# A gated delta-rule layer on one core: the solve of a pair set beside the next pair's substitution, scores in two PSUM homes, and the v convolution split over ScalarE and GpSimd

**Profile.** The page is one execution under the profiler, slowest core; times in us unless marked ns, Lnnn a source line. Parts: engine busy times, 40 slices in busy tenths (PEclk is TensorE's granted clock), DMA queues, the critical chain, the costliest instruction groups (busy, mean ns, idle before and its releaser), DMA issues.

```text
span 257.7 us, 5506 instructions
## 1 busy us (share of the span) xinstructions
PE 196.8 (76%) x2304; PEld 148.6 (58%) x2304; DVE 155.4 (60%) x340; ACT 80.9 (31%) x156; POOL 65.9 (26%) x70
## 2 busy tenths in 40 slices
PE   8999867896799959079998743799790699998050
PEld 4776546364587836067885422599550599896030
DVE  0215887998966653986659098935709824022864
ACT  2009974033652334035430533320022020030632
POOL 7000016400002540800164053003606200062732
PEclk9999999559599998757999795559568555599855
DMA  6999000000000000000000000000000000000002
GB/s 182 301 307 340 3 0 3 0 1 4 0 3 3 3 3 0 0 1 3 3 3 3 0 0 0 0 3 6 0 3 3 0 3 3 3 0 0 0 0 94
DMA packets 7023, 8.23 MB, mean 32 GB/s; under 512 B 1439, under 2 KB 5487, under 8 KB 6999
## 3 DMA queue, kind: packets, MB, share of 16 engines
q1 hardware_dynamic: 6373, 7.78, 9.7%
q10 hardware_dynamic: 626, 0.10, 0.2%
HBM read 7.27 MB, written 0.61 MB: 31 GB/s over the span
## 4 chain that ended last, share of the span: by engine, by line
PE 52%; DVE 30%; issue 8%; ACT 5%; POOL 3%; DVEq 1%; POOLq 0%; ACTq 0%
PE PY L1126 13%; PE PA L1015 10%; DVE conv L628 9%; PE PA L1024 6%; PE PS L1110 5%; PE PS L1069 4%; DVE tri L746 4%; DVE tmp L741 3%; PE PR L1145 3%; PE PA L995 3%; PE PS L995 2%; DVE xg L687 2%; PE PR L1078 2%; DVE osum L783 2%; PE PR L1087 1%
## 5 line engine op out<-in xcount | busy, mean ns | idle before, releaser
L628 DVE SCALAR_TENSOR_TENSOR conv<-xp,tap_sb,conv 128x592 f32<-128x592 f32 x60 | 53.8, 899 | 7.8 <-ACT conv L434 6.8
L339 POOL TENSOR_TENSOR Xd<-E,cst 104x320 f32<-104x320 f32 x8 | 8.9, 1115 | 110.3 <-DVE E L680 110.3
L775 DVE TENSOR_TENSOR y<-R,PY 104x512 f32<-104x512 f32 x24 | 16.5, 686 | 27.3 <-PE PY L1126 27.3
L1126 PE MATMUL PY<-y,ZP 40*40 40x64 f32 x768 | 30.4, 247 | 0.0
L449 ACT ACTIVATE KQ<-conv 128x592 f32<-128x592 f32 x16 | 11.3, 707 | 60.5 <-DVE conv L628 60.4
L1126 PEld LDWEIGHTS PY<-y,ZP 40*40 40x40 f32 x768 | 28.2, 136 | 3.0 <-issue 2.6
L355 POOL TENSOR_TENSOR onrm<-omean,mhalf_c 104x8 f32<-104x8 f32 x8 | 14.2, 1774 | 53.4 <-DVE omean L786 53.4
L1015 PE MATMUL PA<-hT,wk_sb 128*128 128x296 f32 x64 | 23.6, 526 | 1.9 <-ACT xp L425 1.4
L425 ACT ACTIVATE xp<-PA 128x296 f32<-128x296 f32 x40 | 15.3, 414 | 26.5 <-PE PA L1015 26.5
L1135 PE MATMUL PA<-cst,ogn 104*128 104x104 f32 x32 | 5.8, 352 | 22.2 <-ACT xp L425 14.5
L1015 PEld LDWEIGHTS PA<-hT,wk_sb 128*128 128x128 f32 x64 | 14.9, 243 | 9.1 <-issue 6.9
(11 more groups left out here) (144 smaller groups left out, 328.1 us busy)
## 6 DMA issues: line engine op xcount, KB each, us to landing
x_sb<-xT SPq DMA_DIRECT2D x12, 144.0 KB, 3.4
wk_sb<-wk SPq DMA_DIRECT2D x4, 256.0 KB, 6.9
wq_sb<-wq SPq DMA_DIRECT2D x4, 256.0 KB, 7.0
wlin_sb<-wlin SPq DMA_DIRECT2D x6, 128.0 KB, 3.4
wv_sb<-wv SPq DMA_DIRECT2D x4, 128.0 KB, 6.9
wg_sb<-wg SPq DMA_DIRECT2D x4, 128.0 KB, 6.8
wo_sb<-wo SPq DMA_DIRECT2D x1, 512.0 KB, 6.7
out_rows<-res SPq DMA_DIRECT2D x1, 384.0 KB, 2.6
```

The source lines that it names most:

```text
L628: dve.scalar_tensor_tensor(y_c, xp[c][:, j:j + NSEQ * TP].rearrange("p (n t) -> p n t", t=TP)[:, :, 0:T], tap_sb[:, i:i + 1], y_c, ALU.mul ...
L775: dve.tensor_tensor(y[h][:, :, :], R[:, :, h, :], PY[0:ROWS, h, :].rearrange("p (n v) -> p n v", v=VD), ALU.subtract).then_inc(y_made, 1)
L1126: mm = pe.matmul(PY[r, h, n * VD:(n + 1) * VD], ZP[h][r, n, at:at + TP], y[h][r, n, :] if j else R[r, n, h, :], start=True, stop=True)
```

**Starting point.**

| what | value |
|---|---|
| median of 3 runs | 259.45 us (259.29 to 260.57) |
| profiled execution, its own time | 259.83 us |
| span of its trace | 257.7 us |
| mean granted TensorE clock | 0.779 |
| busy: TensorE, VectorE, ScalarE, GpSimd | 196.8, 155.4, 80.9, 65.9 us |

**Task.**

```
q, k = silu(causal_conv4(x @ Wq)), silu(causal_conv4(x @ Wk));  q, k = l2norm(q), l2norm(k)
v = silu(causal_conv4(x @ Wv))
step: state = a_t * (state - b_t * (state k_t) k_t^T) + b_t * v_t k_t^T;  o_t = state q_t
out = o * rsqrt(mean(o*o) + eps) * o_norm_w * silu(x @ Wg);  x1 = hidden + out @ Wo
```

**Modification.**

- The loop of periods now starts at u = -1 on all four engines, and what was the prologue of pair 0 becomes that period. VectorE's conversion of alpha (`split_alpha`) stands ahead of the first substitution in place of behind it.
- In period u all of `spread_alpha`, `scores` and `decayed` for v come first, then `zp` of u, then `v_trans` and `rhs` of u (in the period of its own solve, in place of one earlier), then `replicate` for v, and then the eight solves of u on TensorE stand beside the nine rounds of the substitution of v on VectorE: a `y_round` follows the rounds m = 8 to 3. Output work (`o_norm`, `o_scale`, `o_trans`, `gated`) of pair u moves to period u + 1.
- `scores` and `zp` of head 0 stay in `PS`; those of head 1 go to `PY`, where the solves write. `scores(1, v)` and, in the last period, `zp(1, u)` wait for `copy_o` of the pair before. `E` and `kn` become double.
- The three taps of v leave VectorE. ScalarE makes three products (`v_products`, tiles `vpart`), and GpSimd adds them (`v_sums`) between `own_block(1, v)` and the scaling of the output.
- `proj_done` and `xp_copied` become one semaphore for each c, so that the projections can stand in another order: `project(3, w)` and `gates(u)` are issued in halves between the solves, and v is projected a period later, `project(4, v)`, at the end of a period.
- In the last period, parts of `attn_out` for pairs 0 and 1 stand between the solves, then pair 2, then pair 3 alone.

Of the reordered loops the lines that stand in the new order are shown; the removed ones are those of the functions above.

```diff
+            def v_sums(u):
+                gp.wait_ge(conv0_made[4], u + 1)
+                for j in range(1, KS):
+                    gp.wait_ge(vpart_made, 3 * u + j)
+                    if j > 1:
+                        gp.wait_ge(conv_tap[4], 3 * u + j - 1)
+                    gp.tensor_tensor(conv[4][:, :], conv[4][:, :], vpart[j - 1][:, :], ALU.add).then_inc(conv_tap[4], 1)
...
+            for u in range(-1, NPAIR):
                 v = u + 1
                 if v < NPAIR:
                     own_block(0, v)
                     own_block(1, v)
+                if u >= 0:
+                    v_sums(u)
+                if u > 0:
+                    for h in range(2):
+                        o_scale(h, u - 1)
+                        o_normed(h, u - 1)
+                if v < NPAIR:
+                    k_norm(v)
                     off_diagonal(0, v)
                     off_diagonal(1, v)
...
+            def v_products(w):
+                for j in range(1, KS):
+                    if w > 0:
+                        act.wait_ge(conv_tap[4], 3 * (w - 1) + j)
+                    i = (w * NC + 4) * KS + j
+                    act.activation(vpart[j - 1][:, :].rearrange("p (n t) -> p n t", t=T),
+                                   xp[4][:, j:j + NSEQ * TP].rearrange("p (n t) -> p n t", t=TP)[:, :, 0:T], ACT.Copy,
+                                   scale=tap_sb[:, i:i + 1]).then_inc(vpart_made, 1)
...
+                else:
+                    if w < NPAIR:
+                        copy_xp(0, w)
+                        tap0(0, w)
+                    if w < NPAIR:
+                        copy_xp(1, w)
+                    for h in range(2):
+                        copy_zp(h, 0, u)
+                        copy_zp(h, 1, u)
+                    if w < NPAIR:
+                        tap0(1, w)
+                    silu(4, u)
+                if w < NPAIR:
...
+                    silu(2, w)
+                if u >= 0:
+                    gate(u)
+                if v < NPAIR:
+                    copy_xp(4, v)
+                    tap0(4, v)
+                    v_products(v)
+                if u >= 0:
+                    copy_o(0, u)
+                    copy_o(1, u)
                 if w < NPAIR:
                     silu(3, w)
                     square_q(1, w)
...
+            for u in range(-1, NPAIR):
                 v, w = u + 1, u + 2
+                front, back, ahead = v < NPAIR, u >= 0, w < NPAIR
+                if front:
                     scan(0, v)
                     scan(1, v)
+                if front:
                     decayed(0, v)
+                if front:
                     decayed(1, v)
+                if u > 0:
+                    o_norm(0, u - 1)
+                    o_norm(1, u - 1)
+                if ahead:
+                    tap(0, 1, w)
+                    tap(0, 2, w)
+                if front:
                     block_scales(v)
                     scaled_block(v)
                     spread(0, v)
                     spread(1, v)
                     sub_start(v)
+                if back:
+                    rhs(0, u)
+                    rhs(1, u)
+                if ahead:
+                    tap(0, 3, w)
+                    tap(1, 1, w)
+                if u == -1:
+                    split_alpha()
+                if u == NPAIR - 1:
+                    out_weights()
+                    ffn_weights()
+                if front:
+                    q_norm(v)
+                for m in range(BL - 1, 0, -1):
+                    if front:
                         sub_product(m, v)
+                    if ahead and m == 9: tap(1, 2, w)
+                    if ahead and m == 7: tap(1, 3, w)
+                    if ahead and m in (5, 4, 3): tap(2, 6 - m, w)
+                    if front:
                         sub_difference(m, v)
+                    if back and m in (8, 7, 6, 5, 4, 3):
+                        y_round(m % 2, (8 - m) // 2, u)
+                    if u > 0 and m == 7:
+                        gated(u - 1)
+                if front:
                     sub_end(v)
                     expand(0, v)
                     expand(1, v)
+                if ahead:
                     taps(3, w)
+            o_norm(0, NPAIR - 1)
+            o_norm(1, NPAIR - 1)
+            gated(NPAIR - 1)
...
-                if h == 1:
-                    pe.wait_ge(e_made, 2 * v + 1)
-                elif v > 0:
-                    pe.wait_ge(zp_copied, 4 * v)
+                if h == 0 and v > 1:
+                    pe.wait_ge(zp_copied, 4 * (v - 2) + 2)
+                if h == 1 and v > 1:
+                    pe.wait_ge(osb_made, 2 * (v - 1))
...
+                if u + 1 < NPAIR:
+                    pe.wait_ge(e_made, 2 * (u + 1) + h + 1)
+                elif h == 1:
+                    pe.wait_ge(osb_made, 2 * u)
                 for half in range(2):
-                    if h == 0:
-                        pe.wait_ge(e_made, 2 * u + 2)
-                    else:
-                        pe.wait_ge(zp_copied, 4 * u + half + 1)
...
-                    pe.wait_ge(zp_copied, 4 * u + 2 * h + 2)
+                    pe.wait_ge(zp_copied, 4 * u + 4)
...
+            for u in range(-1, NPAIR):
...
+                    scores(0, v)
+                if ahead:
                     project(0, w)
+                if front:
+                    scores(1, v)
+                if ahead:
                     project(1, w)
+                if back:
+                    zp(0, u)
+                    zp(1, u)
+                if front:
                     q_norm(0, v)
                     q_norm(1, v)
+                if back:
+                    v_trans(u)
+                if ahead:
+                    project(2, w)
+                if front:
                     replicate(0, v)
                     replicate(1, v)
+                if u == NPAIR - 1:
                     pe.wait_ge(wo_ready, 1)
+                for j in range(NB):
+                    for h in range(2):
+                        if back:
+                            solve(h, j, u)
+                    if u > 0 and j == 0:
+                        o_trans(u - 1)
+                    if ahead and j in (1, 2):
+                        project(3, w, (j - 1,))
+                    if back and j in (2, 3):
+                        gates(u, (j - 2,))
+                    if u == NPAIR - 1 and j < NB - 1:
+                        attn_out(j, range(u - 1))
+                if front:
+                    project(4, v)
+                if u == NPAIR - 1:
+                    attn_out(3, range(u - 1))
+                    attn_out(4, range(u - 1))
+                    pe.wait_ge(ot_made, u)
                     for n in range(NT):
+                        attn_out(n, (u - 1,))
+            o_trans(NPAIR - 1)
```

More of the change, by code:

```diff
@@ L127, in vit_layer @@
         conv = [sb(f"conv{c}", [P, NTOK]) for c in range(NC)]
+        vpart = [sb(f"vpart{j}", [P, NTOK]) for j in range(1, KS)]
         KQ = [sb(f"KQ{h}", [P, NSEQ, 2, TP]) for h in range(2)]
@@ L142, in vit_layer @@
         cs = sb("cs", [ROWS, 2 * NCP])
-        kn = sb("kn", [ROWS, 2 * NCP])
+        kn = [sb(f"kn{p}", [ROWS, 2 * NCP]) for p in range(2)]
         eq = sb("eq", [ROWS, 2, 2, NCP])
@@ L222, in vit_layer @@
         parts_step = sem("parts_step")
[L223 to L224 removed]
+        proj_done = [sem(f"proj_done{c}") for c in range(NC)]
+        xp_copied = [sem(f"xp_copied{c}") for c in range(NC)]
         gate_done = sem("gate_done")
@@ L1007, in _, with project @@
             w_of = ((wk_sb, wk_loaded, 0), (wq_sb, wq_loaded, 0), (wk_sb, wk_loaded, 1), (wq_sb, wq_loaded, 1), (wv_sb, wv_loaded, 0))
-            def project(c, w):
+            def project(c, w, halves=(0, 1)):
                 wt, landed, h = w_of[c]
                 pe.wait_ge(landed[w], 16)
-                for half in range(2):
-                    take(half, xp_copied, 10 * w + 2 * c + half + 1)
+                for half in halves:
+                    take(half, xp_copied[c], 2 * w + half + 1)
                     for k in range(DC):
@@ L1016, in project, with gates @@
                                        hT[:, k, half * HTOK:(half + 1) * HTOK], start=(k == 0), stop=(k == DC - 1))
-                    mm.then_inc(proj_done, 1)
-            def gates(p):
+                    mm.then_inc(proj_done[c], 1)
+            def gates(p, halves=(0, 1)):
                 pe.wait_ge(wg_loaded[p], 16)
-                for half in range(2):
+                for half in halves:
                     take(half, gate_silu, 2 * p + half + 1)
@@ L1158, in _ @@
             pe.wait_ge(alpha_act, 5)
-            spread_alpha(0, 0)
-            spread_alpha(1, 0)
-            project(4, 0)
-            scores(0, 0)
-            project(0, 1)
-            scores(1, 0)
-            project(1, 1)
-            q_norm(0, 0)
-            q_norm(1, 0)
-            v_trans(0)
-            replicate(0, 0)
```

(14 more changed lines are left out.)

192 lines of the change are left out of this document (34 added, 158 removed).

**Forecast.** No engine is full: solve (TensorE leads) and substitution (VectorE leads) stand one after the other. Laid side by side, the stretches sum 61 + 38 + 42 + 33 + 42 + 23 = 239, plus 2.1 gives 241 us, range 226 to 256.

**Outcome.** The kernel now needs 3.1% less time.

The changed kernel takes 251.24 us (median of 4 runs, 250.23 to 253.07) against 259.37 for the kernel before on the same chip. The ratio is 0.9691, with an interval of 0.9621 to 0.9761. So it is 8.1 us or 3% faster. The forecast was 241 us, 18.4 us faster, in a range of 226 to 256. Direction and range hold; of the 18.4 us that were forecast, 8.1 came. Ratios leave out runs more than 1.5% above the fastest of their kernel, while medians are of all runs.

What follows compares the result with a forecast made beforehand.

Steps and rivals of the forecast that it cites:

- The overlap of solve and substitution: Loop of a period: TensorE's solves beside VectorE's rounds, VectorE leading; 13.1 us plus 1.0 for GpSimd's masks in period 1.
- The head: Period start up to the second `decayed`: ScalarE's queue lets `scores(1, v)` start at 9.3 us, `decayed` done at 11.4.
- is free at 3.3: After the ninth round TensorE has only half the gates (1.1) and the v projection (2.2), ending at 3.3 us.
- The adds on GpSimd: Middle of a period, up to the first read of `replicate`'s result: adds of 1.2 us each block two taps, 1.4 us.
- The saving on VectorE: Three v taps leave VectorE, saving 2.5 us a period.
- Period 2: Stretch u = 2, without a third pair: between 30 and 35 us depending on TensorE's clock, taken as 33.
- Turn: Behind the ready block: `rhs` 0.6, project(2) 2.2 and `replicate` 1.8 us on the path, plus 3.2 for half speed.
- Tail: Closing stretch after the last `o_trans`: 23.1 us, as before, since it was not touched.
- B: Rival: the clock stays up and the charges for 1.2 GHz fall away; 226 us, chance 0.16.
- D: Rival: TensorE at 1.2 GHz through the loops, y rounds wait, +8 us in each of three periods; 274 us, chance 0.10.
- C: Rival: clock low in about half of each loop and head, +5 us in each of three loops; 256 us, chance 0.17.
- A: The forecast's own sum over all stretches: 241 us, between 232 and 249, chance 0.52.

Runs made afterwards that it cites:

- Experiment 10: Changed kernel with ScalarE reordered: output copies and silu of head 1's q ahead of v's copy, first tap and products, products last; 246.64 us, 0.954.
- Experiment 1: Changed kernel with the three GpSimd adds cut from 592 to 16 elements, v's convolution left incomplete; 246.21 us, 0.951.
- Experiment 2: Changed kernel with v's three taps back on VectorE between the two `decayed`, no products or adds; 245.36 us, 0.947.
- experiment 11: Changed kernel with v taps back, both `o_norm` ahead of the second `decayed`, `replicate` ahead of `project(2, w)`, and ScalarE's copies and silu before v's copy; 230.31 us, 0.888.
- experiment 3: Changed kernel with `replicate` moved ahead of `project(2, w)` on TensorE; 248.97 us, 0.963.
- experiment 4: Changed kernel with unread filler matmuls before `scores(1, 3)`, after each solve of pair 2 and between the two `zp` of pair 3; 254.12 us, 0.982.
- experiment 5: Changed kernel with the solves of pair 2 doing only 4 of 8 columns, half that pair's output left out; 247.19 us, 0.953.
- 7: Changed kernel with both `o_norm` moved ahead of the second `decayed`; median 250.60 us in two groups, ratio 0.958 from the lower two runs.
- 8: Changed kernel with v taps back on VectorE, both `o_norm` ahead of the second `decayed`, and `replicate` ahead of `project(2, w)`; 236.77 us, 0.914.
- 9: Changed kernel with v taps back behind the second `decayed`, `replicate` ahead of `project(2, w)`, and ScalarE's output copies and silu before v's copy; 240.40 us, 0.928.

**Why the prediction was right and wrong.**

**The overlap of solve and substitution: right.** The loop of period 1 was forecast at 14.1 us and took 11.6, with hardly a wait for TensorE in it, and period 0 took 35.2 for 38. The 1.0 us charged for GpSimd's masks beside it did not come, because they are done at 125.8, before the loop starts at 128.2; where the other 1.5 us of period 1 lies was not taken apart. For period 0 the forecast names a start at 1.2 GHz and adds nothing for it.

**The head: wrong by 2.0, 2.4 and 3.0 us in three periods.** The step that failed is "is free at 3.3". The list of TensorE ends a period with the last solve, half of the gates and the v projection, and the last solve was taken as finished when the ninth round is. In period 1 it starts 0.05 us after the ninth round does (95.68, 1.98 us long), so the v projection ends at 5.2 and not at 3.3; in periods 2 and 3 it ends at 4.6 and 6.2. The chain behind it was priced right: 5.9 us from there to `scores(1)`, and 5.96 measured (100.85 to 106.81). In period 2 the same scores then run at 1.2 GHz, 2.36 us for 1.31. In period 3 the second `zp`, forecast at 8.6 behind the ninth round, starts at 11.6 (190.85), 3.0 us late, and that covers the 2.3 us by which the stretch is longer (by its own terms the forecast was 42.7 and entered as 42). Experiment 10 shows that the scores wait for ScalarE's queue, and through it for the v projection: without moving TensorE's work, ScalarE's order alone gives 4.6 us.

**The adds on GpSimd: mis-sized.** The forecast charged 1.4 us of blocking in the middle. Against the same operations undisturbed (0.17 for `omean`, 1.57 for two taps) the adds cost VectorE 1.56 + 0.78 + 1.17 = 3.5 us in period 1, and the `ogn` behind them, which the forecast had at no price there, 0.53 on `n` and 0.84 on `spr` (0.18 and 0.53 undisturbed), together 4.9 in place of 1.4. The turn behind it was 1.1 us shorter than forecast (6.65 for 7.8), and the two make the 2.4 us by which the middle is longer. Two things were missed. An add takes 1.53 us and not 1.2, inside the bounds of 1.04 and 1.7 that the forecast gave: `ogn`, from which the 1.2 was scaled, reads 512 elements and a broadcast. And not only taps wait, but small operations too, for as long as the rest of the add and not for their own size. Experiment 1 gives the adds 3.6, 1.2 and 2.7 us of middle in periods 1, 2 and 0, and 5.0 of the time, and the operations beside them are short without them.
The Trainium skill ("SBUF — State Buffer", section on the two separate sides) has the port pair that both engines share as an exclusive lock for a whole instruction. The forecast worked out 3.6 us a period by that rule and set it aside for the 1.4 from rows. The trace, with 3.5, and experiment 1, with 3.6 in period 1, agree with the rule. That the sums agree so closely is in part luck: three adds take 4.6 us and not 3.6, and a reduction that does not wait, 0.67 us, fills a part of them.

**The saving on VectorE: none.** The 2.5 us of three taps was booked as saved. Experiment 2 puts the taps back into VectorE's wait for the scores, where in period 1 they cost 0.4 us; only in period 0, which lacks that wait, do they cost their whole length. On balance the part of v costs 5.9 us. Without it the change gives 14 us, 5.3%.

**Period 2: 33 forecast, 39.4 measured.** The loops of both ends were priced well: 12.8 us at 1.2 GHz, where the changed kernel has 13.3, and 9.5 at 2.4 GHz, where experiment 11 has 8.95. (Its 30.25 us for the whole period is no check of the 30, since that kernel has other edits besides.) The low-clock end of 35 was 0.8 too high by the forecast's own terms: 42.3 - 10.4 still holds a loop of 10.5, and 3.3 was added as if it were 9.5, so that the table has 34.2. Taking 33 was a hedge between two states, of which one happens: 1.2 us. The rest is the longer head (2.4), a longer middle (2.3, of which experiment 1 gives 1.2 to the adds) and loop (0.5).

**Turn: on the path, but mis-sized.** Half speed for the projection and `replicate` was charged with 3.2 us. In the changed kernel only the projection is slow (4.01 us for 2.26), while `replicate` behind it takes 1.83, so 1.8 us came. That the two stand on the path is shown by experiment 3, 2.3 us by the time.

**Tail: 24.9 for 23.1.** It was taken as untouched. But the last `attn_out` has 3.47 us at 1.2 GHz, where the kernel before had 1.99 (at 236.17). In front of it TensorE now idles 2.70 us before `o_trans(3)`, and before it did not, since the parts of the other pairs ran there. The rest of the 1.8 us is not placed, and that the idle time brings the lower clock is read from the two traces and was not tried.

Of the rivals, B (clock up, 226) did not come true, nor did D: the y operations of periods 0 and 1 wait once, for 1.27 us, and those of period 2 at most 0.66 us each. C (256) is nearer to the time than A (241), but not for its reason: the clock is not low in half of each loop, but from the second scores of period 2 (150.3) almost to its end, and in period 1 the loop ran below its forecast. Of the signs of being wrong, one showed: adds of over 1.5 us. A wait ahead of the second `decayed` was among the signs of being right, and came at 4.66 us; what the forecast had wrong was how late its end lies.

What remains open is what brings the clock back. The first solves of period 2 ran at 0.50 in the changed kernel and in experiments 1 to 5 and 7 to 10, and at the upper level in 11 alone, though TensorE idles 4.03 us in that kernel's head too. It does so one place earlier, before the second `zp`; in experiments 2, 4, 5, 9 and 10 the second `zp` still ran at the upper level, and the solves at the lower one behind an idle stretch of 3.2 to 5.0 us that lies between. The level also differs between executions of the same instructions: up to the loop of period 2 experiment 5 has the lists of the changed kernel, and its two `zp` took 1.63 and 1.27 us there for 2.36 and 2.35. Experiment 11 against 8, which differ only in ScalarE's order, shows what the clock is worth in that period (36.0 against 30.25 us), not what decides it. One of the four runs of 11 took 238.42 us, with a mean granted clock of 0.821 where the others have 0.846 to 0.853; no trace shows in which stretch it fell.

**What to carry to other kernels.**

Before work is taken off an engine, look at where in its list that work stands: three taps in front of a wait cost 0.4 us of a period, and the adds that replaced them blocked that engine for 3.5 us in one period. When two chains are laid side by side, write out what each engine still has in its list at the instant where the period is cut, since an instruction may only begin there that the forecast has as finished. And where a term has two states, forecast each with its chance in place of a value between them.

**What the runs showed of the hardware.**

- An add of 128x592 on GpSimd takes 1.53 us (three in 4.59 from 187.56 on, in the last period), 2.58 ns an element a partition; `ogn` with a broadcast operand has 1.04 for 512, 2.03 ns.
- A VectorE operation of 8 elements can take 1.73 us beside it in place of 0.17. Reductions with one SBUF input (0.67) did not wait.
- TensorE can be busy without a gap and stay at the lower clock: 12.00 us of 12.00 at 0.50 in the changed kernel from 166 to 178, nearly all of it solves and `o_trans`, and 14.00 of 14.00 in experiment 4, as in the last solve of the kernel before.
- The same solves ran at either level in two kernels that differ only in ScalarE's order (3.62 against 1.95 us for a pair, experiments 8 and 11), and the same `zp` at either level in two executions with the same lists (2.35 against 1.27 us).
